# An audio tower on one core: two transposes of the first layer moved within the slot

### What does this kernel compute?

```python
h = tok(x)                       # conv, kernel 2, stride 2, + mean of the pair, layernorm, gamma, beta
h = h + attn0(layernorm(h))      # 16 heads of 16, softmax(SCALE * q k^T) v, out_proj; over the batch of 64
# ffn0: fp4 = quantize and dequantize to E2M1 in blocks of 16
def ffn0(x):
    xq = fp4(x)
    hh = silu(xq @ fp4(w_gate).T) * (xq @ fp4(w_up).T)      # 704 wide
    return fp4(hh) @ fp4(w_down).T
h = h + ffn0(layernorm(h))
h = h + attn1(layernorm(h))      # 16 heads of 64, phi_q, phi_k, cumulative sums over tokens
h = h + ffn1(layernorm(h))       # layernorm with gamma and beta, fc1, silu, fc2, 0.5 * residual branch
```

### What was edited?

In TensorE's slot, xq's transpose of tile t-3 moves from the end of slot t-1 to slot t, behind conv and before the scores; the attention's transpose moves behind the first half of gate and up. ScalarE's slot follows: xqT is copied after v and before h1's copy and the first tanh, and attT is copied after this tanh. The waits for the shared bank are renumbered to the new order; the operations and their sizes stay as they are.

```diff
@@ -441,9 +441,9 @@
                 def xq_transpose(t):
-                    bank_free(pe, t, [("ln1T_copied", t, 1, 1)],
-                              [("attT_copied", t - 2, 1, 1), ("xqT_copied", t - 3, 1, 1)])
-                    wait(pe, "xq_ready", t - 1)
+                    bank_free(pe, t, [("ln1T_copied", t - 1, 1, 1)],
+                              [("attT_copied", t - 3, 1, 1), ("xqT_copied", t - 4, 1, 1)])
+                    wait(pe, "xq_ready", t - 2)
                     transposes(tp, [(128 * c, xq[:, 128 * c:128 * (c + 1)]) for c in range(KC)], "xq_transposed")
@@ -541,12 +541,14 @@
                 def slot(t, par):
                     if exists(t, 0):
                         conv(t, par)
+                    if exists(t, 3):
+                        xq_transpose(t)
                     if exists(t, 1):
                         scores(t)
+                    if exists(t, 3):
+                        gateup(t, 0)
                     if exists(t, 2):
                         att_transpose(t)
-                    if exists(t, 3):
-                        gateup(t, 0)
                     if exists(t, 4):
                         hq_transpose(t)
                     if exists(t, 2):
@@ -564,8 +566,6 @@
                         v_product(t)
                     if exists(t, 1):
                         pv_product(t, 1 - par)
-                    if exists(t, 2):
-                        xq_transpose(t)
@@ -619,13 +619,16 @@
                 def slot(t, par):
                     if exists(t, 1):
                         v_copy(t, 1 - par)
+                    if exists(t, 3):
+                        wait(act, "xq_transposed", t - 2)
+                        wait(act, "gateup_done", t - 3, 2)
+                        copy(xqT[:], tp[:, 0:256], "xqT_copied")
+                        h1_copy(t, 1 - par)
+                        tanh(t - 3, 0)
                     if exists(t, 2):
                         wait(act, "att_transposed", t - 1)
                         wait(act, "outproj_done", t - 2)
                         copy(attT[:], tp[:, 0:256], "attT_copied")
-                    if exists(t, 3):
-                        h1_copy(t, 1 - par)
-                        tanh(t - 3, 0)
                     if exists(t, 1):
                         wait(act, "shift_step", t, SHIFT)
                         act.activation(P[:], P[:], ACT.Exp, scale=SCALE0).then_inc(S["probs_ready"], 1)
@@ -655,10 +658,6 @@
                     if exists(t, 0):
                         k_copy(t)
-                    if exists(t, 2):
-                        wait(act, "xq_transposed", t - 1)
-                        wait(act, "gateup_done", t - 2, 2)
-                        copy(xqT[:], tp[:, 0:256], "xqT_copied")
```

### Where does the old version spend its time?

The page is one execution under the profiler, slowest core; times in us unless marked ns, Lnnn a source line. Parts: engine busy times, 40 slices in busy tenths (PEclk is TensorE's granted clock), DMA queues, the critical chain, the costliest instruction groups (busy, mean ns, idle before and its releaser), DMA issues.

```text
span 5073.4 us, 118238 instructions
## 1 busy us (share of the span) xinstructions
PE 4667.1 (92%) x42264; PEld 3957.5 (78%) x42264; DVE 3344.4 (66%) x7099; ACT 2488.4 (49%) x5312; POOL 1860.9 (37%) x2016
## 2 busy tenths in 40 slices
PE   3999999999999984999999999999999999999997
PEld 2777777777777764888888888888888888888886
DVE  4788888888888873566556556556556556556555
ACT  1555555555555542454444445445455445445453
POOL 1444444444444431234334334334333333333333
PEclk9999999999999996999999999999999999999998
DMA  2000000000000001000000000000000000000000
GB/s 77 19 22 19 21 22 20 21 22 20 20 22 21 19 15 38 8 8 11 11 8 11 11 8 11 11 8 8 14 8 8 13 10 8 11 11 8 14 5 10
DMA packets 64997, 79.87 MB, mean 16 GB/s; under 512 B 8758, under 2 KB 51126, under 8 KB 64438
## 3 DMA queue, kind: packets, MB, share of 16 engines
q1 hardware_dynamic: 64566, 74.07, 5.0%
HBM read 49.40 MB, written 24.64 MB: 15 GB/s over the span
## 4 chain that ended last, share of the span: by engine, by line
PE 48%; POOL 5%; issue 4%; DVE 3%; ACT 2%; ACTq 0%; POOLq 0%; DMA 0%; DVEq 0%; SPq 0%
PE bA L872 9%; PE bA L874 8%; PE bA L873 8%; PE bO L1172 3%; PE bS L1149 3%; PE bO L1180 2%; PE bB L872 2%; PE bA L1235 2%; PE bB L1135 2%; PE bB L873 2%; PE bB L1136 2%; PE bB L874 2%; PE bA L1236 1%; POOL res L1552 1%; POOL res L1550 1%
## 5 line engine op out<-in xcount | busy, mean ns | idle before, releaser
L1533 POOL TENSOR_TENSOR sqs_lo<-sq,sqs_hi 128x768 fp32r<-128x768 f32 x256 | 476.7, 1862 | 981.1 <-ACT sqs_hi L1288 973.4
L1379 DVE TENSOR_TENSOR qk_lo<-bA,qk_hi 128x384 fp32r<-128x384 f32 x512 | 283.4, 554 | 651.4 <-ACT qk_hi L1288 651.2
L1307 ACT ACTIVATE phi<-bB 128x768 f32<-128x768 f32 x256 | 207.9, 812 | 762.5 <-PE bB L1136 762.5
L1525 POOL TENSOR_TENSOR yT_lo<-tanh_y,yT_hi 128x384 fp32r<-128x384 f32 x256 | 258.4, 1009 | 585.6 <-ACT yT_hi L1288 585.6
L1288 ACT ACTIVATE qk_hi<-bA 128x384 fp32r<-128x384 f32 x512 | 251.2, 491 | 220.1 <-PE bA L874 220.1
L471 PE MATMUL gu<-gate_sb,xqT 128*128 128x352 f32 x752 | 265.7, 476 | 22.4 <-DVE hh L724 20.7
L1297 ACT ACTIVATE sq<-bA 128x384 f32<-128x384 f32 x512 | 250.2, 489 | 61.7 <-DVE qk_lo L1379 61.7
L500 PE MATMUL bank<-down_sb,hqT 128*128 128x256 f32 x1128 | 279.0, 389 | 1.0 <-ACT hqT L577 1.0
L1389 DVE TENSOR_TENSOR aT<-bS,mask 128x896 f32<-128x896 f32 x256 | 276.8, 1081 | 0.8 <-PE bS L1154 0.8
L1337 ACT ACTIVATE pre<-bA,fc1b,fc1s 128x384 f32<-128x384 f32 x256 | 172.1, 672 | 209.2 <-PE bA L1236 208.6
L617 ACT ACTIVATE tanh_g<-gu 128x352 f32<-128x352 f32 x188 | 87.1, 463 | 379.9 <-PE gu L471 379.9
(11 more groups left out here) (228 smaller groups left out, 14741.4 us busy)
## 6 DMA issues: line engine op xcount, KB each, us to landing
xT<-in_x SPq DMA_DIRECT2D x94, 256.0 KB, 2.7
h_scratch<-h SPq DMA_DIRECT2D x188, 64.0 KB, 1.9
hx<-h_scratch SPq DMA_DIRECT2D x32, 256.0 KB, 2.8
out<-res SPq DMA_DIRECT2D x32, 256.0 KB, 2.2
hx<-h_scratch SPq DMA_DIRECT2D x64, 64.0 KB, 2.6
out<-res SPq DMA_DIRECT2D x64, 60.0 KB, 1.9
q<-in_fc_q SPq DMA_DIRECT2D x2, 1024.0 KB, 6.5
wq_sb<-in_wq SPq DMA_DIRECT2D x1, 1024.0 KB, 5.1
```

The source lines that it names most:

```text
L1379: dve.tensor_tensor(dst, src, hi.bitcast(fp32), ALU.subtract).then_inc(S[done], 1)
L1533: pool.tensor_tensor(sqs[1][:], sq[:], sqs[0][:].bitcast(fp32), ALU.subtract).then_inc(S["sq_lo"], 1)
```

### How fast was the old version?

| | before |
|---|---|
| median of 3 runs | 5073.05 us (5072.8 to 5075.46) |
| profiled execution: its time, its span | 5075.35 us, 5073.4 us |
| granted TensorE clock, mean | 0.979 |
| 200 to 1800 us (first layer): clock | 1.00 |
| busy in these 1600 us: PE, DVE, ACT, POOL | 1516, 1313, 862, 658 us |
| busy in the whole span: PE, DVE, ACT, POOL | 4667, 3344, 2488, 1861 us |

### Did it help?

New time over old: 1.0056, so slower.

| | before | after |
|---|---|---|
| median of 5 runs | 5074.07 us (5072.8 to 5075.46) | 5103.01 us (5100.33 to 5103.51) |
| profiled span | 5073.4 us | 5101.6 us |
| first instruction of the second layer starts at | 1922.7 us | 1950.3 us |
| first scores of the second layer start at | 1991.2 us | 2018.5 us |

The kernel became slower, by less than 2% but clear of the noise: the ratio is 1.0056, 95% interval 1.0041 to 1.0070. Of the 28.2 us that the span grew by, 27.6 had come together at the second layer's first instruction and 27.3 at its first scores, so the loss lies in the first layer. That layer reaches further than "about 166 to 1841 us": before the change its 94 groups of scores start from 95.3 to 1858.0 us.

What follows compares the result with a forecast made beforehand. The prediction took the first layer's loop from scores through h1 to the divided attention as the bound: 18.84 + 0.2 = 19.04 us per slot against 19.0, +3 us over about 88 slots, hence 5076 us, 5060 to 5090 in 8 of 10 cases.

Steps and rivals of the forecast that it cites:

- The gaps that the change removes: TensorE, first layer: per slot the 0.6 us idle for xq and 0.22 us for hh's first half go.
- TensorE alone: First layer: by TensorE's work only, a slot would shrink from 19.0 to about 18.5 us.
- A second loop, as tight, would set the slot: First layer: scores wait for the divided attention, VectorE's last work of a slot; this loop sets the slot, 0.16 us shorter.
- That loop's length before the delay: Scores' start to next att's end, 18.69 us, plus 0.16 us that the scores wait for it: 18.84 us.
- h1 delayed by 0.2 us: First layer: the out projection waits for attT's copy, now behind the first tanh, so h1 comes 0.2 us later.
- the forecast's way to a faster kernel: Copy overlaps the transposes, hq's transpose hides its delay: slot 18.84 us, kernel 5059 us; faster by over 0.2% given 0.18.
- Everything behind h1 is serial up to att: VectorE and GpSimd, first layer: all work behind h1 is serial up to att, so the tanh's 0.27 us is lost.
- The sum: First layer's slot: 18.84 + 0.2 = 19.04 us against 19.0, over about 88 slots +3 us; second layer unchanged.
- The slower case named: attT's copy on ScalarE comes 0.4 us late and the kernel takes 5091 us; slower was given 0.26.

### Why was the prediction wrong, though its mechanism held?

The forecast was 5076 us, range 5060 to 5090, with no change the likeliest. Measured were 5103.01 us against 5074.07, ratio 1.0056 (interval 1.0041 to 1.0070). The main cause: ScalarE now copies the transposed attention (attT) behind the first tanh. All times here are counted from the start of a slot's scores; a slot is one step of the first layer's pipeline, 19.0 us long before. The copy was done 1.88 us behind the scores' start and is now done at 4.52 us, later than the out projection used to start (4.32 us). The projection starts at 4.66 us, the h1 sum on VectorE that reads it (the attention's residual sum) moved from 5.50 to 5.88 us, and the 13.26 us of serial work from h1 to the end of att, the divided attention for which the next scores wait, stayed within 0.02 us. With this copy alone put behind the tanh, and TensorE's order left as it was, the kernel took 5124.11 us against 5074.61, 1% more; with only the transpose of xq (the FFN's quantized input) and its copy moved it took 5067.92 us.

Point by point:

- **The gaps that the change removes.** Right. TensorE idled 0.6 us per slot for xq and 0.22 us for the first half of hh (the FFN's inner product), and both waits are gone. TensorE alone was put at about 18.5 us per slot, though 19.0 less these two gaps is 18.2; measured it is 19.29 us less the 1.23 us of the wait that is left, 18.06 us. Nothing hung on this number, as the other loop is longer.
- **A second loop, as tight, would set the slot.** Right, and it is why closing those gaps brings so little. The scores wait for the divided attention 1.2 us per slot in the kernel after. With xq's move alone, 0.6 us of wait for xq turned into 0.77 us of wait for the attention, and the slot fell by 0.05 us only.
- **That loop's length before the delay: 18.84 us.** Too short. It was 18.69 us, read in one slot, plus 0.16 us of signalling. The loop has two slots per turn: att is done at 18.69 us in one and 18.81 in the other, so the mean is 18.75 + 0.15 = 18.90 us. With xq's move alone the slot was 18.95 us, as h1 came 0.03 us later there. The gain was put at 0.16 us per slot and was 0.05 in that run, 0.10 without h1's part: it is the fall of the time from att's end to the next scores from 0.25 us in the mean to 0.15. This is the smaller part of the miss: 0.06 us in 88 slots is 5 us.
- **h1 delayed by 0.2 us.** The right place, mis-sized; this is the step that failed. It measured 0.385 us (5.495 to 5.88). The tanh was expected 0.27 us earlier, the distance between the starts of the attention's transpose, which now stands later, and of gate and up; it came 0.17 us earlier (done at 4.24 instead of 4.41). The transpose's removal shifted gate's start by 0.26 us, but gate's four matmuls then took 1.44 us instead of 1.35. It is not xqT's later copy that costs this tenth, as the tanh was done at 4.24 us too when the attention's transpose and copy alone were moved. The projection therefore started 0.34 us later where 0.22 was expected. And h1 followed it by 1.14 and 1.30 us in the two slots of the loop's turn, against 1.12 and 1.23 before, as the projection's four matmuls took 1.10 us instead of 1.03. In the first of the two slots only 0.02 of these 0.07 us show, because h1 had there been held some 0.05 us longer by VectorE's own operation before it (done at 5.52 us). VectorE now waits 0.53 us per slot for the projection. That hq's transposes on TensorE would hide the copy's delay, the forecast's way to a faster kernel, did not come about: the projection followed their start by 0.66 us before and by 0.95 us after.
- **Everything behind h1 is serial up to att.** Right, and the firmest part: 13.26 us before, 13.27 after, and 13.27 to 13.28 with xq's part alone, the attention's part alone and attT's copy alone moved, for h1 anywhere from 5.50 to 6.05 us.
- **The sum.** 18.84 + 0.2 = 19.04 us was forecast; measured it is 18.90 + 0.385 = 19.29 us. Against the 19.00 of before this is 0.29 us, over the 93 slots 26.9 us, and the second layer began 27.6 us later. The pieces were held uncertain by 0.1 us, 9 us in all, and the range ended 14 us above the forecast; the two terms erred to the same side by 0.24 us together, 21 us in 88 slots. The slower case named, a copy 0.4 us late and 5091 us, was the mechanism that came about, with about this delay. Its price was put too low: 18.84 + 0.4 us is 0.24 us over 19.0, in 88 slots 21 us and 5094 us, and with the 18.90 us of the loop 5099 us.

The Trainium skill, page Perfetto Trace Analysis, section Optimization Strategy, advises to find the gaps on the engine one optimizes for, and what semaphore each waits for, and to make those dependencies start sooner or finish faster. The trace agrees with it on where to look and shows what it takes: on TensorE (1516 of 1600 us busy) the move of xq alone closed the gap at xq without making the work that everything waits for sooner, and it came back as a gap at the scores, 65.2 us in 85 slots beside 50.5 in 85 before.

### What carries over to other kernels?

In a software pipeline whose slots repeat, look for the loop from one engine's work in a slot to the same work in the next, through all engines, and time it in every slot of a loop's turn. Filling an idle gap of the busiest engine gains only what that other loop leaves over (here 0.05 us of 0.6, with xq's transpose alone moved); delaying an operation that stands on it costs in full. When a copy moves behind another operation on its engine, compare its new end with the start of its reader, and take the other's gain from durations of both operations, not from the distance of two starts: a copy that is long done may be the one that the loop comes to hang on.

### What did the runs show of the hardware?

- Taking two transposes (0.44 us) from between two groups of matmuls made the end of the next group 0.17 us earlier. Whichever group follows the scores, its first weight load stands behind 0.39 us without work on the load side, and gate's four matmuls took 1.44 us there. Behind the transposes they took 1.35 us in the kernel before and with attT's copy alone moved, and 1.38 us with xq's part alone moved.
- The out projection's four matmuls took 1.03 us where attT had been copied 2.4 us or more before (the kernel before, and xq's part alone moved) and 1.10 us in the three kernels where they started 0.14 us behind the copy's end. Why was not tried.
- The h1 sum of the same code starts 0.16 us later in one slot of the loop's turn than in the other (5.80 and 5.96 us), although the projection starts at 4.66 us in both; before it was 0.11 us. It is there in all five kernels (0.10 to 0.16 us). Counted from the end that the profile gives for the projection's last matmul, the late one starts 0.20 us behind it in all five. The early one starts 0.04 us behind it in the three kernels with the late copy and 0.09 us in the other two, where VectorE's operation before h1 ends only then, so their smaller difference is this hold. What makes the 0.16 us was not tried and stays open. The Trainium skill, page Perfetto Trace Analysis, section Tensor Engine Instruction, says that the profiler estimates the end of a matmul and doesn't observe it; so the projection's true end can't be read here, and the trace can't tell a later end from a later start on VectorE.
